# A windowed-attention kernel: the first score block ahead of q's first projection, q's second projection behind the first weighting

**Profiler page.** The page is one execution under the profiler, slowest core; times in us unless marked ns, Lnnn a source line. Parts: engine busy times, 40 slices in busy tenths (PEclk is TensorE's granted clock), DMA queues, the critical chain, the costliest instruction groups (busy, mean ns, idle before and its releaser), DMA issues.

```text
span 1774.2 us, 33900 instructions
## 1 busy us (share of the span) xinstructions
PE 1635.2 (92%) x11139; PEld 1463.2 (82%) x11139; DVE 1183.0 (67%) x3643; ACT 991.6 (56%) x2405; POOL 1022.1 (58%) x1019
## 2 busy tenths in 40 slices
PE   2379999999999999999999999999999999999998
PEld 1268988889888898889888888888888899888987
DVE  7845667667666667666766666766676676665664
ACT  2245665556655666556655566556565566655653
POOL 3535656576556656556665755656564575665651
PEclk8579999999999999999999999999999999999999
DMA  4624543535353543444435354445434444434540
GB/s 170 139 46 84 96 81 66 111 65 98 69 99 69 102 87 66 90 87 90 85 72 95 71 96 81 78 90 97 77 68 97 77 91 81 88 65 84 102 81 13
DMA packets 79678, 150.88 MB, mean 85 GB/s; under 512 B 12688, under 2 KB 28816, under 8 KB 75408
## 3 DMA queue, kind: packets, MB, share of 16 engines
q1 hardware_dynamic: 79504, 148.71, 42.3%
HBM read 18.64 MB, written 4.19 MB: 13 GB/s over the span
## 4 chain that ended last, share of the span: by engine, by line
PE 73%; DVE 11%; issue 6%; ACT 2%; POOL 2%; SPq 1%; DMA 1%; DVEq 0%; POOLq 0%
PE pv_bank L1132 23%; PE ring L1038 11%; PE ring L1093 9%; PE acc L1157 8%; PE score L1116 7%; PE score L1118 7%; DVE junk L862 3%; PE ring L1142 3%; PE ring L1047 3%; DVE oT_lo L883 1%; DVE x_in L739 1%; PE ring L1069 1%; SPq L362 1%; DMA kT_low<-k_second 1%; PE ring L1028 1%
## 5 line engine op out<-in xcount | busy, mean ns | idle before, releaser
L862 DVE CUSTOM_DVE_ANT_0 junk<-ring,mask,sink 128x384 bf16<-128x384 f32 (+1 forms) x1024 | 559.0, 549 | 398.8 <-PE ring L1093 383.8
L1132 PEld LDWEIGHTS pv_bank<-v,stage 128*128 128x128 f32 x5120 | 686.8, 193 | 41.7 <-ACT stage L608 15.9
L1132 PE MATMUL pv_bank<-v,stage 128*128 128x65 f32 x5120 | 691.9, 266 | 13.0 <-DVE o_norm L877 12.0
L529 POOL TENSOR_SCALAR_AFFINE_SELECT stage<-stage 128x512 f32<-128x512 f32 x384 | 239.8, 638 | 483.5 <-ACT stage L608 482.9
L608 ACT ACTIVATE stage<-score 128x512 f32<-128x512 f32 x640 | 371.9, 595 | 208.8 <-PE score L1118 202.0
L1093 PE MATMUL ring<-kT_high,qT_full 128*128 128x384 f32 (+1 forms) x1024 | 371.8, 363 | 31.7 <-DMA kT_low<-k_second 15.5
L1116 PE MATMUL score<-qT_full,kT_high 128*128 128x512 f32 x640 | 265.5, 415 | 0.0
L1118 PE MATMUL score<-qT_high,kT_low 68*128 68x512 f32 x640 | 255.4, 399 | 0.0
L1093 PEld LDWEIGHTS ring<-kT_high,qT_full 128*128 128x128 f32 x1024 | 197.6, 193 | 60.5 <-issue 21.8
L662 ACT ACTIVATE oT_hi<-ring 128x256 fp32r<-128x256 f32 x256 | 96.9, 379 | 216.3 <-PE ring L1142 216.3
L641 ACT ACTIVATE qT_high<-ring,ident 4x256 fp32r<-4x256 f32 x512 | 196.4, 452 | 4.7 <-PE ring L1069 1.7
(11 more groups left out here) (114 smaller groups left out, 2625.6 us busy)
## 6 DMA issues: line engine op xcount, KB each, us to landing
qT_high<-qT_full SPq DMA_DIRECT2D x64, 512.0 KB, 4.5
qT_full<-q_first SPq DMA_DIRECT2D x64, 256.0 KB, 4.2
qT_full<-q_first_hi SPq DMA_DIRECT2D x64, 256.0 KB, 5.3
qT_full<-q_second SPq DMA_DIRECT2D x64, 256.0 KB, 4.1
qT_full<-q_second_hi SPq DMA_DIRECT2D x64, 256.0 KB, 5.3
kT_high<-k_first_hi SPq DMA_DIRECT2D x128, 64.0 KB, 2.5
kT_high<-k_second_hi SPq DMA_DIRECT2D x128, 64.0 KB, 2.5
x_res<-in_x SPq DMA_DIRECT2D x11, 512.0 KB, 6.1
```

The lines of the kernel that those rows point to most:

```text
L529: nc.gpsimd.affine_select(out=pr, in_=pr, compare_op=ALU.is_ge, fill=0.0, base=0, pattern=[[0, GROUP], [sign, P]], channel_multiplier=-sign) \
L862: nc.vector.tensor_tensor_reduce(junk[:, h % 2, 0:cols], ring[h % 2][:, 0:cols], mask[:, m0:m0 + cols], 1.0, sink[:, col:col + 1], ALU.add ...
L1132: last = nc.tensor.matmul(pv[:, h, :], prob[:, q % 2 * 3 + n, h * P:(h + 1) * P], v[:, slot, k, :], start=(n == 0), stop=(n == len(BLOCKS[ ...
```

**Starting point.**

- three runs: 1775.34, 1781.91, 1782.21 us, median 1781.91 us
- profiled execution: 1775.93 us, span 1774.2 us
- granted TensorE clock, mean: 0.975 of full speed
- PE (TensorE matmuls) busy: 1635.2 us, 92% of the span
- PEld (weight loads): 1463.2 us, 82%
- DVE (VectorE): 1183.0 us, 67%
- POOL (GpSimd): 1022.1 us, 58%
- ACT (ScalarE): 991.6 us, 56%
- chain that ended last: PE 73%, DVE 11%, issue 6%

**Task.**

```python
xn = _layernorm(x, axis=-1)
q = einsum('bqm,muh->bquh', xn, Wq) + bq      # 32 heads of 64
k = einsum('bkm,mvh->bkvh', xn, Wk) + bk      # 8 heads of 64
v = einsum('bkm,mvh->bkvh', xn, Wv) + bv
q = _interleaved_rope(q, cos, sin) * SCALE
k = _interleaved_rope(k, cos, sin) * SCALE
scores = einsum('bquh,bkuh->buqk', q, repeat(k))
scores = where(abs(pos[:, None] - pos[None, :]) <= 128, scores, NEG)
probs = softmax(concatenate([scores, sink_logits], -1), -1)
s = einsum('bquh,uhm->bqm', einsum('buqk,bkuh->bquh', probs[..., :-1], v), Wo) + bo
x_q = (xn / scale).astype(float8_e4m3fn).astype(float32)
out = x + s * silu(einsum('bsi,oi->bso', x_q, w) + bias)
```

**Patch.** In slot 0 TensorE computes the first score block before q's first projection, and q's second projection comes behind the first head's weighting. On ScalarE the first exponential comes ahead of q_even's eviction. In slots 1 to 3 nothing changes.

```diff
@@ scalar engine, step
+                    if real(it):
+                        exps(it, q, 0)
                     if q == 0 and real(a):
                         even_out(a)
                     if real(it):
-                        exps(it, q, 0)
                         exps(it, q, 1)
                     if q == 0 and real(a):
                         odd_out(a)
@@ tensor engine, step
+                    if real(it):
+                        scores(it, q, 0)
                     if q == 0 and real(it + 2):
                         queries(it + 2, 0)
-                    if real(it):
-                        scores(it, q, 0)
                     row(0)
                     if real(it):
                         scores(it, q, 1)
-                    if q == 0 and real(it + 2):
-                        queries(it + 2, 1)
                     maxima_turn()
                     if heads_at(it, q)[1] == 2:
                         extra()
                         weighed(0)
+                        if q == 0 and real(it + 2):
+                            queries(it + 2, 1)
                         third()
                         row(2)
                         weighed(1)
```

**Effect.** Slower: a run takes 1.1% more time than it did.

| | before | after |
|---|---|---|
| timed median | 1782.06 us | 1801.45 us (1798.01 to 1802.80) |
| ratio | | 1.0109, 95% interval 1.0072 to 1.0145 |
| profiled execution | 1775.93 us, span 1774.2 us | 1802.80 us, span 1801.1 us |
| PE busy | 1635.2 us | 1655.9 us |
| DVE, POOL busy | 1183.0, 1022.1 us | 1183.0, 1022.0 us |

The change makes the kernel 19.4 us slower. The two profiled executions are 26.9 us apart, more than the medians: later runs of the kernel before lay between 1775 and 1791 us, so its profiled one is a quick one.

A forecast was written before the change was run, and what follows sets the result against it. The prediction took TensorE's order to set the pace: 25 us of added waiting less 8 us of filled waits, about 17 us on 1781.9 and a little less, gave 1797 us, range 1782 to 1809.

The forecast's parts named there:

- The cause: Slot 0, TensorE: with the first weighting moved out, the row block of head 1 waits for q_odd's eviction; 23 to 28 us.
- The size of the loss: Row block of head 1: some 0.36 us a step, up to 0.44 us, becomes waiting; 23 to 28 us over 64 steps.
- The gain against it: First projection: the score block ahead fills 22 waits for row maxima, 5.9 us recorded, perhaps 9 us with overlap.
- paid almost in full: TensorE's order: an added wait costs nearly its whole length, as few gaps exist and waits are a few us per cause.
- The sum: Whole kernel: 25 us lost less 8 gained, about 17 us on 1781.9 and a little less, giving 1797 us.

**Why the prediction was right.**

In what follows k is the number of a step in its sequence, 0 to 7, and slot 0 the part of a step that holds both projections of q. A slot is timed from the last output projection of one to that of the next. Each half of q is projected by TensorE into one bank and read out of it by ScalarE (its eviction, q_even or q_odd); the row block of head 1, a matmul for the row maxima, then writes the same bank.

- **The cause.** The prediction said that TensorE is bound by its own order, and that moving q's second projection behind the first weighting uncovers the eviction of q_odd, for which the row block of head 1 must wait, as both use the same bank. This is the main cause of the 19.4 us (1782.06 to 1801.45 us), and it was shown three times. In the trace of the changed kernel the row block waits for q_odd in all 60 steps from 150 us on; before, no such wait was recorded there. With the second projection moved alone the kernel took 1809.72 us, 27.7 us more than before. With the whole change and an eviction 0.21 us shorter it took 1783.62 us. The uncovered eviction costs some 0.43 us of TensorE's time a step, and the score block ahead gives some 10 us of that back. ScalarE's new order is no part of it: with the whole change on TensorE and ScalarE's order as before the kernel took 1803.7 us.
- **The size of the loss.** Forecast were 0.36 to 0.44 us a step, 23 to 28 us. With the projection moved alone slot 0 grew by 0.39 to 0.48 us in the steps k = 0 to 6; at 0.43 us the 64 steps would make 27.5 us, and all slots at full clock added up to 26.5 us. The estimate came from one subtraction: the distance of 1.17 us that the eviction needs, less what still lies inside it.
- **The gain against it.** Forecast were some 8 us from the row-maxima waits that the score block fills, with 5.9 us recorded as idle. In the steps k = 0, 2 and 6 the loss of 0.43 us was cancelled to within 0.03 us, so each wait was worth 0.42 us and 24 of them 10 us. A recorded idle time of 0.16 us stood for 0.42 us of TensorE's time: a matmul's modelled end overlaps the next start, and the first matmul behind the wait took 0.33 us of pace in place of 0.23.
- **q_even.** Forecast was that q_even's eviction still fits ahead of the late second projection. It did, with 0.06 us to spare (1042.22 to 1042.28 us) and no wait after 150 us. But it fits only because of the late place: with the score block ahead and the second projection in its old place, it waits 12.1 us recorded in 60 steps, and the kernel took 1798.75 us. With q_even's eviction shortened by 0.21 us the same order took 1784.81 us. Each half of the change loses by itself, by a different eviction.
- **What the forecast left out.** It took each cause of TensorE's waits for a few us. The largest were in truth 17.6 us for the linear layer's bias, 11.6 us for normalised outputs and 8.8 us for the transfer of keys, and the last of these bears on the step k = 7. There the first weighting now comes ahead of the second projection and meets an output normalisation that VectorE finishes late, behind two operations of 1.67 us. Slot 0 grew by 1.34 us there, not by 0.43. The wait is the last row here, of the changed kernel; it names the exponentials' tile but ends with o_norm's write at 715.02 us:

```profile
710.57 1.67 DVE L774 TENSOR_TENSOR x_in<-x_in,ffn_e 128x512 f32<-128x512 f32 x1
712.27 1.67 DVE L777 TENSOR_TENSOR xq<-x_in,ffn_e 128x512 bf16<-128x512 f32 x1
...
714.60 0.42 DVE L878 TENSOR_TENSOR o_norm<-pv_bank,rden 128x256 f32<-128x256 f32 x1
...
715.17 0.63 PE L1133 MATMUL pv_bank<-v,stage 128*128 128x65 f32 x4 [0.68 <-ACT stage L608]
```

  The next slot gave all of the 1.34 us back in five of seven sequences, since the keys whose transfer it had waited for had then landed. This wait from 150 us on, first before, then after:

```profile
PE ring L1093 <- DMA kT_low<-k_second: 8.8, 7, 1.7
```

```profile
PE ring L1094 <- DMA kT_low<-k_second: 1.3, 1, 1.3
```

  So "paid almost in full" did not hold in k = 7: an added wait there took the place of one that stood behind it.
- **The sum.** The slots at full clock add up to 17.0 us, just the 17 us forecast. This closeness is in part luck. The gain was 2 us larger than forecast and k = 7 cost some 2 us less, while slot 0 grew by 0.47 to 0.49 us in k = 1, 4 and 5, above the 0.44 us of the forecast. The measured 19.4 us are 2.4 us more than the slots give, which is within their interval (0.72% to 1.45%, 13 to 26 us).
- **The clock** was not in the forecast. In slots 0 and 1 of the step k = 1 the granted clock fell to 1.2 GHz, half of the full 2.4 GHz, in 7 of the 7 sequences from 350 us on. Before, it had fallen there in one, and once more behind a wait of 1.74 us for keys in a step k = 7. TensorE had waited 1.6 us (0.95 in the last of the seven) for the linear layer's bias on VectorE, and the clock fell 0.1 to 1.5 us behind that wait's end. The same wait stood there before, where the clock fell once in seven; new is the wait for q_odd, which ends 0.8 us before that one begins. No run separates the two. The stretch behind it, before and after (busy time and count of PE, PEld, DVE, ACT and POOL, then PEclk, DMA share, GB/s; first the kernel before, then the changed one):

```profile
351.00:355.00 4.00, 4.00 (x31) 3.63 (x30) 3.02 (x13) 2.86 (x7) 1.91 (x3) 1.00 0.68 169
```

```profile
354.00:358.00 4.00, 4.00 (x20) 3.49 (x20) 2.08 (x8) 1.32 (x4) 0.56 (x1) 0.58 0.59 151
```

  TensorE got through 20 matmuls there and not 31. Six of the seven sequences took 16.4 to 18.7 us for the two slots in place of 14.5, and the seventh 15.7 in place of 13.9. Of this 0.5 us is the wait for q_odd, and 1.3 to 1.6 us are the clock; in one sequence, where it stayed low for 10.2 us and into slot 2, the clock cost 4.5 us. In all it cost some 13 us in the changed kernel's profiled run and 3.6 us in that of the kernel before. With the 17.0 us of the order this gives 26.6 us, and the profiled pair differs by 26.9.

  How the medians share in this is open, as only one run of each kernel has a trace. The count of such places is not fixed by the change either: with the second projection moved alone the clock fell there in 4 of 7 sequences, with the score block moved alone in 6, and with the halved evictions of q_odd and q_even in 3 and in 1. Keeping the projection early in k = 1 only exchanged the wait for q_odd for one for q_even, at 1798.93 us. The Trainium skill says in "TensorE: Matmul & The Clock Gate", Part 1, that the clock is low by default and that activity of TensorE releases it; the traces of both kernels agree in so far as every low stretch between 150 and 1700 us lies at or just behind the end of a wait of 0.95 to 1.74 us, among TensorE's longest.

The Trainium skill, "Perfetto Trace Analysis", section "Matmuls", advises that independent groups of matmuls rotate through different banks so that the eviction of one overlaps the next group. The case agrees as far as it goes: both halves of q and the row block share one bank, and eviction time without a cover is paid on TensorE one to one (0.21 us less eviction, 0.20 to 0.28 us less slot). That another bank would remove the wait was not tried.

**What to carry to other kernels.**

Where two writers of one bank have an eviction between them, add up the work that lies between them in the writer's order, and compare it with the distance from the last matmul's start to the first start that the eviction allows (here 1.17 us). If it is no longer, nothing may be moved out of it, however small the waits in the trace look. Moving a piece ahead to fill one wait takes it away from where it stood, so look for what it covered there (here the score block covered q_even, the weighting q_odd) and move both only if the new places are covered as well. Read TensorE's recorded idle time as a lower bound, and take the distance of starts instead. An added wait is paid in full only where no later wait gives way to it, as one did in k = 7.

**What the runs showed of the hardware.**

A recorded wait of TensorE of 0.16 us cost 0.42 us of its time, and one of 0.27 us cost some 0.43 us. The first matmul of a projection behind such a wait took 0.10 us longer to the next start than the others of its group (0.33 us and 0.23). An eviction of 128x256 took 0.475 us and one of 128x512 0.687 us, so half of the columns saved 0.21 us and not half of the time.
